# State sums of the first two batches as TensorE products, and the middle chain, router and experts in earlier slots

## The chip, the cores and the metric

One core of one Trainium2 chip runs the whole program. The metric is device time in microseconds, of which the median over runs is compared; lower is better.

## The reference

Per batch of 512 tokens with 128 features (8 batches), all in fp32: a layer norm and a Mamba block, a dense feed-forward layer, then a router with the two best of 8 experts.

```python
xz = x @ in_proj_w.T ; xin, z = split(xz)
xc = silu(conv(xin, 8 taps) + conv_b)
dt, B, C = split(xc @ x_proj_w.T)            # B, C: 16 states
delta = softplus(dt @ dt_proj_w.T + dt_proj_b)
h[t] = h[t-1] * exp(delta * A) + delta * B * xc   # scan over t, 16 states
y = sum over states (h * C) + xc * D_param
x = x + (y * silu(z)) @ out_proj_w.T
x = x + relu(layernorm(x) @ w1.T + b1) @ w2.T + b2
...
p = softmax(layernorm(x) @ router_w) ; keep and renormalise the top 2 -> cw
x = x + sum over experts e: cw[e] * silu(t @ w1[e]) @ w2[e]
```

## The kernel before

The features of a batch lie on the 128 partitions, its 512 tokens in the free dimension. There are nine units: batches 0 to 6 whole, and batch 7 as two halves of 256 tokens. All engines run the same software pipeline, written out by hand: rounds i from -2 to 11, each of 16 slots n, one slot per state of the scan. In round i (in this text "round i" is the one in which unit i is scanned) six stages work on six units: NORMS i+2, FRONT i+1 (convolution's activation, delta, z, B and C), SCAN i, MIDDLE i-1 (sum over states, output projection, feed-forward), EXPERT i-2 (router and experts) and TAIL i-3 (what of the experts reaches past slot 15: a list entry of 16 or more is slot minus 16 of the next round). `stages` (L52) gives them. Every engine takes its instructions in the order of the slots; what is not ready holds up all behind it.

Scan: in slot n TensorE broadcasts row B of state n+2 to all partitions (L425, three PSUM banks), VectorE multiplies it with u for state n+1 (`drive`, L729), then scans state n (L834). POOL multiplies the result with row C, which DMAs have spread over the partitions of hC (L960).

Sum over states: POOL issues in slots 8 and 12 two accumulating DMAs (L952), which add states 0 to 3 onto 4 to 7 and these onto 8 to 11. The rest is VectorE's in slot 0 of the next round: `sum_pairs` (L736), `sum_quad` (L741), `sum_total` (L748, L752), all between the scans of states 0 and 1. POOL then gates the sum (L973), TensorE projects it ("out", L373), VectorE forms x1 (L865).

TensorE's further work in a round is the list `turns` (L322), with the slot of each product, its stage and its bank of pG; before a product TensorE waits until the product before it in the list on the same bank has been read. Experts: `expert_hidden` (L443, six matmuls into pH0 and pH1, fp32r in three parts) at HIDDEN_AT, Silu by ScalarE (L575) at SILU_AT, `expert_out` (L453, 16 matmuls into the single bank pO) at OUT_AT; the weighing by cw at WEIGH_AT, by ScalarE (L543) for even experts, by VectorE (L806) for odd ones. The input of the experts is x3T in two parts, high by ScalarE (L615) and low by VectorE (L858), from the transposes t3 (L383) of the third normalisation (ScalarE, `normalise(3)`), which needs the residual (L908), its statistics, and POOL's `invert(3)`. The router: product (L367), `router_head` (L759, L761), exponent (L662), `router_tail` (L780 to L795), which ends with cw.

## Time and profile before

| | |
|---|---|
| Median of the runs before | 525.66 us (524.71 to 526.64) |
| The profiled execution | 529.21 us, span 527.4 us |
| TensorE busy | 435.6 us, 83% |
| VectorE busy | 419.9 us, 80% |
| ScalarE busy | 410.4 us, 78% |
| POOL busy | 367.7 us, 70% |
| Mean granted TensorE clock | 0.922 |

Durations by operation, whole units, as the page's groups and the timelines have them:

| Operation | us |
|---|---|
| Scan of one state on VectorE, L834 | 1.21, the next operation starts 1.13 after it |
| Drive on VectorE, L729 | 0.67 to 0.69 |
| Pair sum, quad sum, total on VectorE, L736, L741, L752 | 1.23, 0.69, 0.69 |
| hC on POOL, L960 | 1.27 |
| Output product, 16 matmuls, L453 | 1.95 |
| Hidden product, 6 matmuls, L443 | 1.56 |
| ffn, half of the tokens, 16 matmuls, L414 | 1.95 |
| Router product, 12 matmuls, L367 | 1.59 |
| Weighing of one expert, 4 operations: VectorE L806, ScalarE L543 | 1.10, 1.16 |
| Table load of ScalarE | 1.28 |
| Decay on ScalarE, L523 | 0.67, six in 3.8 |
| Normalisation on ScalarE, 4 operations, L530 | 1.64 |
| POOL's invert, L927 to L932 | 2.0 |

The page gives each engine's busy time, the groups of instructions by line and the chain of work that ended last, which wanders over all engines here (TensorE 40%, ScalarE 20%, VectorE 18%). The timelines list operations with start, duration, what they are, and in brackets how long the engine was idle before and who released it. The spans of successive TensorE operations overlap, as their ends are modelled and contain the pipeline's latency.

### The profile page before, as it was taken

How to read it: one execution, taken by the hardware profiler on the slowest of the kernel's cores; microseconds unless marked ns; L12 is line 12 of the kernel's file. 1: busy time of each engine (PE TensorE's matmuls, PEld its weight loads, DVE VectorE, ACT ScalarE, POOL GpSimd, SP SyncE). 2: the span in 40 equal slices, each digit the busy share in tenths (PEclk: the TensorE clock that was granted, in tenths of full speed). 3: DMA queues.
4: the chain of work that ended last, by engine and by line, in shares of the span. 5: the costliest groups of instructions: out<-in, count | busy, mean ns of one | idle time of the engine just before them, and what ended most of it. 6: DMA issues, size and time to landing. Idle time of an engine off the chain costs nothing.

```text
span 527.4 us, 7984 instructions
## 1 busy us (share of the span) xinstructions
PE 435.6 (83%) x2485; PEld 340.4 (65%) x2485; DVE 419.9 (80%) x837; ACT 410.4 (78%) x787; POOL 367.7 (70%) x409
## 2 busy tenths in 40 slices
PE   1776473686789988998889889978998998999896
PEld 0553152254567866787658676867796777888885
DVE  3366889998989799979998899899989668866331
ACT  3499766668499958995989789879985978875673
POOL 3465985997579757976788679877976775665221
PEclk9987657768689989998999999999998999999999
DMA  7652375066306540565046514651453063250000
GB/s 226 205 237 86 72 196 213 2 173 178 128 4 169 151 159 2 130 193 180 0 83 160 190 71 85 170 206 45 91 151 101 1 122 90 71 81 2 21 10 11
DMA packets 20810, 58.89 MB, mean 112 GB/s; under 512 B 2048, under 2 KB 13872, under 8 KB 15136
## 3 DMA queue, kind: packets, MB, share of 16 engines
q1 hardware_dynamic: 16640, 41.60, 22.7%
q0 software_dynamic: 4128, 16.78, 16.0%
q8 instruction: 20, 0.33, 0.3%
q14 instruction: 22, 0.18, 0.1%
HBM read 39.24 MB, written 2.36 MB: 79 GB/s over the span
## 4 chain that ended last, share of the span: by engine, by line
PE 40%; ACT 20%; DVE 18%; issue 9%; POOL 8%; DMA 4%; SPq 1%; POOLq 0%; DVEq 0%; ACTq 0%
PE pO L453 13%; PE pH L443 10%; ACT dA L523 6%; POOL hC L960 5%; PE pG L414 4%; PE pG L393 4%; DVE hs L834 3%; PE pG L422 3%; DMA hC<-hC 3%; DVE hC L736 2%; ACT L523 2%; PE pG L373 2%; DVE hC L741 2%; DVE ysum L748 2%; DVE pBC L729 2%
## 5 line engine op out<-in xcount | busy, mean ns | idle before, releaser
L960 POOL TENSOR_TENSOR hC<-hs,hC 128x512 f32<-128x512 f32 (+1 forms) x144 | 174.7, 1237 | 55.8 <-DVE hs L834 55.7
L834 DVE TENSOR_TENSOR_SCAN hs<-dA,pBC 128x512 f32<-128x512 f32 (+1 forms) x128 | 146.1, 1141 | 0.3
L453 PEld LDWEIGHTS pO<-m2w,hm 128*128 128x128 f32 x1024 | 123.8, 194 | 13.0 <-issue 11.2
L453 PE MATMUL pO<-m2w,hm 128*128 128x128 f32 x1024 | 128.9, 278 | 2.1 <-ACT ym L543 1.5
L443 PE MATMUL pH<-x3T,m1wp 128*128 128x512 f32 (+1 forms) x432 | 115.5, 404 | 9.3 <-ACT hm L575 9.2
L729 DVE TENSOR_TENSOR pBC<-u,pBC 128x512 f32<-128x512 f32 (+1 forms) x144 | 90.0, 626 | 33.0 <-PE pBC L425 32.6
L575 ACT ACTIVATE hm<-pH 128x512 f32<-128x512 f32 (+1 forms) x144 | 72.6, 548 | 39.4 <-PE pH L443 38.4
L443 PEld LDWEIGHTS pH<-x3T,m1wp 128*128 128x128 f32 x432 | 76.0, 196 | 29.3 <-ACT hm L575 11.5
L425 PE MATMUL pBC<-bc,sel 96*128 96x512 bf16 (+1 forms) x144 | 57.0, 401 | 45.2 <-DVE hs L834 43.7
L523 ACT ACTIVATE dA<-delta,negA 128x512 f32<-128x512 f32 (+1 forms) x144 | 84.5, 666 | 0.2
L940 POOL TENSOR_TENSOR xs<-xs,ym 128x512 f32<-128x512 f32 (+1 forms) x36 | 44.2, 1229 | 29.5 <-DVE ym L806 29.5
L425 PEld LDWEIGHTS pBC<-bc,sel 96*128 96x128 bf16 x144 | 14.5, 103 | 76.5 <-DVE hs L834 57.0
L393 PE MATMUL pG<-xnT,convw 128*128 128x512 f32 (+1 forms) x216 | 59.1, 426 | 4.2 <-ACT xnT L610 4.2
L806 DVE SCALAR_TENSOR_TENSOR ym<-pO,cw,ym 128x128 f32<-128x128 f32 x128 | 36.1, 342 | 32.0 <-PE pO L453 31.9
L393 PEld LDWEIGHTS pG<-xnT,convw 128*128 128x128 f32 x216 | 43.0, 213 | 13.0 <-ACT xn L598 5.1
L543 ACT ACTIVATE ym<-pO,cw 128x128 f32<-128x128 f32 x128 | 37.0, 376 | 6.6 <-PE pO L453 6.1
L422 PE MATMUL pG<-x2T,f1w 128*128 128x512 f32 (+1 forms) x72 | 36.3, 587 | 4.7 <-ACT hid L678 4.7
L414 PE MATMUL pG<-f2w,hid 128*128 128x128 f32 x256 | 33.6, 288 | 0.6 <-ACT hid L678 0.6
L414 PEld LDWEIGHTS pG<-f2w,hid 128*128 128x128 f32 x256 | 32.7, 203 | 2.1 <-ACT hid L678 1.8
L930 POOL TENSOR_TENSOR rstd<-vare,neghalf 128x4 f32<-128x4 f32 (+2 forms) x27 | 30.8, 1141 | 2.3
L530 ACT ACTIVATE xn<-xs,shift,rstd 128x128 f32<-128x128 f32 x64 | 26.6, 489 | 3.1 <-POOL shift L932 2.9
L973 POOL TENSOR_TENSOR ysum<-ysum,zs 128x512 f32<-128x512 f32 (+1 forms) x9 | 10.3, 1144 | 26.3 <-DVE ysum L752 26.3
(106 smaller groups left out, 654.8 us busy)
## 6 DMA issues: line engine op xcount, KB each, us to landing
hC<-crows SPq DMA_DIRECT2D x28, 1024.0 KB, 4.7
hC<-hC POOLq DMA_DIRECT2D x14, 1024.0 KB, 7.0
hC<-crows SPq DMA_DIRECT2D x8, 512.0 KB, 3.8
hC<-hC POOLq DMA_DIRECT2D x4, 512.0 KB, 5.3
out<-xs SPq DMA_DIRECT2D x7, 256.0 KB, 5.7
hid<-in_moe_w SPq DMA_DIRECT2D x1, 1024.0 KB, 6.3
m2w<-in_moe_w SPq DMA_DIRECT2D x1, 1024.0 KB, 6.7
xs<-in_x SPq DMA_DIRECT2D x2, 256.0 KB, 2.9
```

The source lines that it names most:

```text
L393: last = nc.tensor.matmul(wide(pg, b), convw[w][:, tap, :], xnT[a][:, tap:tap + length(b)], start=(k == 0), stop=(k == 3 * KC - 1))
L414: last = nc.tensor.matmul(tok(pg, part), hid[:, k, part * P:(part + 1) * P], f2w[:, k, :], start=(k == 0), stop=(k == HF - 1))
L422: nc.tensor.matmul(wide(pg, b), f1w[:, k * P:(k + 1) * P], wide(x2T, b), start=True, stop=True).then_inc(hid_mm, 1)
L425: nc.tensor.matmul(wide(bank, b), sel[:, row:row + 1].broadcast_to([BCP, P]), of(bc, b), start=True, stop=True).then_inc(done, 1)
L443: last = nc.tensor.matmul(wide(pH[f], b), m1wp[w][:, e, f * P:(f + 1) * P], wide(x3T[a], b), start=(k == 0), stop=(k == 2))
L453: last = nc.tensor.matmul(tok(pO, j), hm[:, (e % 2) * FE + f, j * P:(j + 1) * P], m2w[:, e, f, :], start=(f == 0), stop=(f == FE - 1))
L523: nc.scalar.activation(dA[:, n, 0:length(b)], of(delta, b), ACT.Exp, scale=negA[:, n:n + 1]).then_inc(dA_done, 1)
L575: nc.scalar.activation(hm[:, (e % 2) * FE + f, 0:length(b)], wide(pH[f], b), ACT.Silu).then_inc(silu_done, 1)
L729: nc.vector.tensor_tensor(wide(B_bank(b, n), b), of(u, b), wide(B_bank(b, n), b), ALU.mult).then_inc(dBx_done, 1)
L834: nc.vector.tensor_tensor_scan(hs[:, n % R_H, 0:length(scan)], dA[:, n, 0:length(scan)], wide(B_bank(scan, n), scan), carry[:, n:n + 1] if ...
L940: nc.gpsimd.tensor_tensor(xu(b), xu(b), ym[:, 1, 0:length(b)], ALU.add).then_inc(acc_done, 1)
L960: nc.gpsimd.tensor_tensor(hC[:, n, 0:length(scan)], hs[:, n % R_H, 0:length(scan)], hC[:, n, 0:length(scan)], ALU.mult).then_inc(hC_done, 1)
```

## The change

For units 0 and 1 (PE_SUMMED = 2) the sum over states is no longer made by accumulating DMAs and VectorE. TensorE multiplies each hC of a state with the identity and accumulates in the bank pH0 (unit 0) or pH1 (unit 1), which the experts don't use before round 2: state n-2 in slot n, the last two in slot 0 of the next round. VectorE then makes ysum in one operation from that bank.

In all rounds the middle chain (x2T, the four hidden products h0 to h3, ffn, residual, statistics, third normalisation) is one or two slots earlier, t3 is in slot 14 of the same round instead of slot 1 of the next, the high part of x3T in slot 15, its low part in slot 0, the router's product in slot 1, its head in slot 2, exponent in slot 3, tail in slot 4. All four lists of the experts are two slots earlier.

```diff
+PE_SUMMED = 2
...
+        def added(b):
+
+            return b - PE_SUMMED + 1
...
-                        if b >= 1 and q < 2:
-                            sp.wait_ge(quad_added[q], 16 * b)
+                        if 1 <= b <= PE_SUMMED:
+                            sp.wait_ge(sum_mm, NS * (b - 1) + 4 * q + 4)
+                        elif b >= 1 and q < 2:
+                            sp.wait_ge(quad_added[q], 16 * added(b - 1))
...
-        HIDDEN_AT = [2, 4, 6, 8, 10, 12, 14, 16]
-        SILU_AT = [3, 5, 7, 9, 11, 13, 15, 17]
-        OUT_AT = [5, 7, 9, 11, 13, 15, 17, 19]
+        HIDDEN_AT = [0, 2, 4, 6, 8, 10, 12, 14]
+        SILU_AT = [1, 3, 5, 7, 9, 11, 13, 15]
+        OUT_AT = [3, 5, 7, 9, 11, 13, 15, 17]
...
-        WEIGH_AT = [6, 8, 10, 12, 14, 16, 18, 20]
+        WEIGH_AT = [4, 6, 8, 10, 12, 14, 16, 18]
...
-        FFN_AT = (12, 12, 13, 13)
+        FFN_AT = (10, 10, 11, 11)
...
-            turns = [("t3", (1,), EXPERT, 1, x3T_done, 1, 1), ("out", (2,), MIDDLE, 1, x1_done, 1, 1),
-                     ("delta", (3,), FRONT, 0, delta_read, 1, 1), ("router", (4,), EXPERT, 1, rlog_done, 1, 1),
-                     ("z", (5,), FRONT, 0, zs_done, 1, 1), ("t2", (6,), MIDDLE, 1, x2T_done, 1, 1),
-                     ("bc", (7,), FRONT, 0, glim_done, 1, 1), ("h0", (7,), MIDDLE, 1, hid_done, HF, 1),
-                     ("h1", (8,), MIDDLE, 1, hid_done, HF, 2), ("h2", (9,), MIDDLE, 1, hid_done, HF, 3),
-                     ("h3", (10,), MIDDLE, 1, hid_done, HF, 4), ("ffn", FFN_AT, MIDDLE, 1, res_done, 1, 1),
-                     ("t1", (12,), NORMS, 0, xnfull_done, 1, 1), ("conv", CONV_AT, NORMS, 0, xc_done, 1, 1)]
+            turns = [("router", (1,), EXPERT, 1, rlog_done, 1, 1), ("out", (2,), MIDDLE, 1, x1_done, 1, 1),
+                     ("delta", (3,), FRONT, 0, delta_read, 1, 1), ("z", (5,), FRONT, 0, zs_done, 1, 1),
+                     ("t2", (5,), MIDDLE, 1, x2T_done, 1, 1), ("h0", (6,), MIDDLE, 1, hid_done, HF, 1),
+                     ("bc", (7,), FRONT, 0, glim_done, 1, 1),
+                     ("h1", (7,), MIDDLE, 1, hid_done, HF, 2), ("h2", (8,), MIDDLE, 1, hid_done, HF, 3),
+                     ("h3", (9,), MIDDLE, 1, hid_done, HF, 4), ("ffn", FFN_AT, MIDDLE, 1, res_done, 1, 1),
+                     ("t1", (12,), NORMS, 0, xnfull_done, 1, 1), ("t3", (14,), MIDDLE, 1, x3T_done, 1, 1),
+                     ("conv", CONV_AT, NORMS, 0, xc_done, 1, 1)]
...
+            def sum_state(b, n):
+                pe.wait_ge(hC_done, b * NS + n + 1)
+                nc.tensor.matmul(wide(pH[b], b), ident[:, :], hC[:, n, 0:length(b)], start=(n == 0),
+                                 stop=(n == NS - 1)).then_inc(sum_mm, 1)
+
+            def sum_states(st, n):
+
+                if st[SCAN] is not None and st[SCAN] < PE_SUMMED and n >= 2:
+                    sum_state(st[SCAN], n - 2)
+                if st[MIDDLE] is not None and st[MIDDLE] < PE_SUMMED and n == 0:
+                    sum_state(st[MIDDLE], NS - 2)
+                    sum_state(st[MIDDLE], NS - 1)
...
                 for f in range(FE):
+                    if b * NE + e == 0 and f < PE_SUMMED:
+                        pe.wait_ge(ysum_done, 2 * f + 2)
...
                         b, m = state_at(st, m)
                         if b is not None:
                             broadcast_B(b, m)
+                    sum_states(st, n)
...
+            def sum_from_pe(b):
+                dve.wait_ge(sum_mm, NS * (b + 1))
+                if b >= 1:
+                    dve.wait_ge(out_mm, b)
+                nc.vector.scalar_tensor_tensor(out=wide(ysum, b), in0=of(xc, b), scalar=vec[:, V_D:V_D + 1],
+                                               in1=wide(pH[b], b), op0=ALU.mult, op1=ALU.add).then_inc(ysum_done, 2)
...
-                    if n == 0 and middle is not None:
+                    if n == 0 and middle is not None and middle < PE_SUMMED:
+                        sum_from_pe(middle)
+                    elif n == 0 and middle is not None:
                         sum_quad(middle, 2)
                         sum_total(middle, 2)
                         sum_pairs(middle, 3)
                         sum_quad(middle, 3)
                         sum_total(middle, 3)
-                    if n == 1 and expert is not None:
+                    if n == 0 and expert is not None:
                         dve.wait_ge(x3hi_done, expert + 1)
...
+                    if n == 2 and expert is not None:
+                        router_head(expert)
                     if n == 2 and middle is not None:
                         dve.wait_ge(out_mm, middle + 1)
...
-                    if scan is not None and n in (8, 12):
+                    if scan is not None and scan >= PE_SUMMED and n in (8, 12):
```

Not printed: on ScalarE the high part of x3T moves from slot 1 of the next round to slot 15, the router's exponent from 5 to 3, the second normalisation from 5 to 4, x2T from 6 to 5, the four Relu from slots 7 to 10 to slots 6 to 9, the third normalisation from 15 to 13. On VectorE the third gathering moves from 15 to 13, the residual with its statistics from 14 to 12, the router's tail from 5 to 4. On POOL `invert(3)` moves from 15 to 13. The counts of the remaining waits of `sum_pairs`, `sum_quad` and `sum_total` follow `added`.

## Rows read from the trace of the kernel before

**Rows 1.** Windows, rounds 1 to 5, 7, 8, and what follows; busy time with instruction count.

```profile
core 0: us, PE busy (x) PEld busy (x) DVE busy (x) ACT busy (x) POOL busy (x), PEclk, DMA share, GB/s
75.50:121.20 45.70, 30.55 (x104) 19.10 (x104) 42.78 (x64) 29.18 (x47) 36.15 (x36) 0.73 0.45 135
121.20:179.60 58.40, 47.60 (x243) 36.01 (x243) 50.26 (x94) 46.98 (x87) 43.44 (x43) 0.85 0.44 129
179.60:235.10 55.50, 50.95 (x297) 39.93 (x297) 50.52 (x96) 47.77 (x91) 43.16 (x44) 0.97 0.37 109
235.10:291.00 55.90, 50.91 (x296) 40.37 (x295) 50.59 (x96) 47.72 (x91) 43.11 (x44) 0.97 0.40 112
291.00:342.80 51.80, 47.94 (x296) 38.29 (x295) 48.27 (x92) 45.33 (x86) 41.24 (x44) 1.00 0.45 129
...
393.10:439.50 46.40, 43.14 (x283) 35.90 (x282) 34.99 (x88) 36.67 (x78) 32.05 (x52) 0.96 0.33 80
439.50:476.80 37.30, 34.37 (x238) 29.47 (x237) 30.30 (x77) 30.00 (x64) 24.24 (x33) 1.00 0.33 71
476.80:527.40 50.60, 42.83 (x325) 38.84 (x324) 18.22 (x64) 28.97 (x75) 14.65 (x25) 1.00 0.04 12
```

**Rows 2.** Timeline of VectorE, slots 0 and 1 of round 3; start, duration, what.

```profile
184.23 0.68 DVE L741 TENSOR_TENSOR hC<-hC 128x512 f32<-128x512 f32 x1
184.94 1.67 DVE L748 SCALAR_TENSOR_TENSOR ysum<-xc,vec,hC 128x512 f32<-128x512 f32 x1
...
188.51 0.69 DVE L752 TENSOR_TENSOR ysum<-ysum,hC 128x512 f32<-128x512 f32 x1
...
190.84 0.67 DVE L858 TENSOR_TENSOR x3T<-pG,x3T 128x512 fp32r<-128x512 f32 x1
```

**Rows 3.** Timeline of TensorE, slots 0 to 2 of round 3.

```profile
185.30 1.56 PE L443 MATMUL pH<-x3T,m1wp 128*128 128x512 f32 x6
...
190.99 0.39 PE L425 MATMUL pBC<-bc,sel 96*128 96x512 bf16 x1 [1.66 <-DVE hs L834]
```

**Rows 4.** Timeline of VectorE, the first and the last sum of unit 0.

```profile
77.14 1.23 DVE L736 TENSOR_TENSOR hC<-hC 128x1024 f32<-128x1024 f32 x1 [0.28 <-DMA hC<-hC]
...
84.71 0.69 DVE L752 TENSOR_TENSOR ysum<-ysum,hC 128x512 f32<-128x512 f32 x1
```

**Rows 5.** Timeline of TensorE, fp32 products of 128x512 in rounds 1 and 3; hidden product, round 2.

```profile
108.20 2.07 PE L422 MATMUL pG<-x2T,f1w 128*128 128x512 f32 x2 [0.35 <-ACT hid L678]
...
137.63 2.91 PE L443 MATMUL pH<-x3T,m1wp 128*128 128x512 f32 x6
...
209.37 1.02 PE L404 MATMUL pG<-xc,xbcw 128*96 128x512 f32 x2
...
210.24 1.02 PE L422 MATMUL pG<-x2T,f1w 128*128 128x512 f32 x2
...
219.21 1.13 PE L422 MATMUL pG<-x2T,f1w 128*128 128x512 f32 x2
```

**Rows 6.** Timelines of ScalarE and VectorE, exponent, tail and first weighing, rounds 3, 6.

```profile
202.71 0.21 ACT L662 ACTIVATE rexp<-rlog 128x32 f32<-128x32 f32 x1
...
207.88 1.16 ACT L543 ACTIVATE ym<-pO,cw 128x128 f32<-128x128 f32 x4
...
202.95 0.45 DVE L780 TENSOR_TENSOR pdif<-rexp 128x256 f32<-128x256 f32 x1 [0.56 <-ACT rexp L662]
...
204.89 1.21 DVE L791 SCALAR_TENSOR_TENSOR tsafe<-rsum,tsum 128x4 f32<-128x4 f32 x1
...
206.34 1.02 DVE L795 TENSOR_TENSOR cw<-topp,tinv 128x32 f32<-128x32 f32 x1
...
366.91 0.16 DVE L791 SCALAR_TENSOR_TENSOR tsafe<-rsum,tsum 128x4 f32<-128x4 f32 x1
```

**Rows 7.** Timelines of TensorE and ScalarE, second half of ffn and third normalisation, round 3.

```profile
227.80 1.95 PE L414 MATMUL pG<-f2w,hid 128*128 128x128 f32 x16
...
239.71 1.64 ACT L530 ACTIVATE xn<-xs,shift,rstd 128x128 f32<-128x128 f32 x4
```

More of the change, by code:

```diff
@@ L644, in body @@
                         nc.scalar.activation(wide(reld, front), wide(pG[BANK["delta"]], front), ACT.Relu, bias=bias).then_inc(delta_read, 1)
-                    if middle is not None and n == 6:
+                    if middle is not None and n == 5:
                         act.wait_ge(t2_mm, middle + 1)
@@ L672, in body @@
                         normalise_input(norms)
-                    if middle is not None and 7 <= n < 7 + HF:
-                        k = n - 7
+                    if middle is not None and 6 <= n < 6 + HF:
+                        k = n - 6
                         act.wait_ge(hid_mm, middle * HF + k + 1)
@@ L690, in body @@
                         gate(st, front)
-                    if middle is not None and n == 15:
+                    if middle is not None and n == 13:
                         act.wait_ge(t2_mm, middle + 1)
                         normalise(3, middle, xn2, xu(middle))
+                    if middle is not None and n == 15:
+                        act.wait_ge(t3_mm, middle + 1)
+                        if middle >= 1:
+                            act.wait_ge(ehid_mm, middle * NE * FE)
+                        nc.scalar.activation(wide(x3T[0], middle), wide(pG[BANK["t3"]], middle), ACT.Copy).then_inc(x3hi_done, 1)
             rounds(body)
@@ L820, in body @@
                         statistics(2, middle, wide(x1, middle))
-                    if n == 0 and middle is not None:
+                    if n == 0 and middle is not None and middle >= PE_SUMMED:
                         sum_pairs(middle, 2)
@@ L824, in body @@
                         gather(0, norms)
-                    if middle is not None and n == 15:
+                    if middle is not None and n == 13:
                         gather(3, middle)
@@ L839, in body @@
                         gather(2, middle)
-                    if n == 5 and expert is not None:
+                    if n == 4 and expert is not None:
                         router_tail(expert)
@@ L849, in body @@
                             weigh(b, e)
-                    if n == 0 and middle is not None:
+                    if n == 0 and middle is not None and middle < PE_SUMMED:
+                        sum_from_pe(middle)
+                    elif n == 0 and middle is not None:
                         sum_quad(middle, 2)
@@ L904, in body @@
                         split([w[:, :] for w in zw], inw[:, D:2 * D], zw_split)
-                    if n == 14 and middle is not None:
+                    if n == 12 and middle is not None:
                         dve.wait_ge(ffn_mm, middle + 1)
@@ L950, in body @@
                         if k == 1:
-                            pool.wait_ge(quad_added[0], 16 * (scan + 1))
+                            pool.wait_ge(quad_added[0], 16 * added(scan))
                         nc.gpsimd.dma_start(hC[:, n - 4:n, 0:length(scan)], hC[:, n - 8:n - 4, 0:length(scan)],
@@ L995, in body @@
                         nc.gpsimd.tensor_tensor(of(u, front), of(delta, front), of(xc, front), ALU.mult).then_inc(u_done, 1)
-                    if n == 15 and middle is not None:
+                    if n == 13 and middle is not None:
                         invert(3, middle)
```

19 lines of the change are left out of this document (6 added, 13 removed).

## The prediction

> **What bounds the kernel now.** I read, in this order, the windows by round, and then the timelines of all engines through one full round, with the durations by operation in the table above for what repeats. A round is counted from the B broadcast that TensorE issues in slot 15 (it feeds slot 1 of the next round). [rows 1] shows two things. The full rounds 3 and 4 take 55.5 and 55.9 us with VectorE busy 50.5 and TensorE busy 51, so neither engine has more than 5 us to spare; rounds 5 to 7 get lighter (51.8 down to 46.4) as the half units come in. Rounds 1 and 2 are different: in round 1 TensorE is busy 30.6 of 45.7 us at a mean clock of 0.73, and VectorE 42.8.
>
> Inside round 3 (it starts at 179.6) the binding changes hands. From the start to about 29.5 us later VectorE and ScalarE lead: the sums over states hold VectorE [rows 2], and TensorE fills that time with the hidden product of expert 7, the t3 transposes and the output product of expert 6, standing idle only 1.66 us before the broadcast at 190.99 [rows 3]. From then on TensorE leads, with hardly a gap, until the round ends.
>
> **Sums on TensorE (rounds 0 and 1).** Removed per unit: two POOL DMA issues (0.88 us of POOL each) with their 7 us landings, and on VectorE two pair sums, two quad sums and two totals. At the boundary 0 to 1 these hold VectorE from 77.14 to 85.40 [rows 4], less one scan of 1.13: 7.1 us. Added: one operation of some 0.7 us that reads PSUM. What is late next is TensorE: the last two identity products wait for POOL's last two hC, then 0.9 us each, while VectorE can already scan state 0. I take a gain of 4 us at this boundary, with bounds 7 (TensorE on time) and 1 (half clock and conv products ahead of them). The same at the boundary 1 to 2, where the block is the same length. The price: 32 fp32 products of 128x512. One such product is two matmuls; it spans 1.02 to 1.13 us at the full clock and 2.07 at the lower level of 1.2 GHz, and two such products in a row start 0.87 apart [rows 5]. Round 1 gets 16 of them, 14 to 18 us at the full clock, in a round where TensorE has 15 us free. So TensorE becomes nearly the bound of round 1, and I charge 4 us there, bounds 0 and 15 (all at the lower level). Round 0 has no experts and no middle chain; products of 1 to 2 us fit beside scans that come every 1.7 us or more; POOL gains two issues; zero, bounds -2 and +4. Net of the sums: -4 us. The loads of C rows wait for sum_mm instead of quad_added: SP's queue is not later than before.
>
> The clock: behind the idle stretch of the boundary 1 to 2 the six matmuls of a hidden product took 2.91 us; with work ahead of them they take 1.56 [rows 3, 5]. More work in rounds 0 and 1 should raise the 0.73. The Trainium skill ("TensorE: Matmul & The Clock Gate", section "What's actually happening") says that the throttled state is the default and that activity releases it; by it the charge of 4 us for round 1 would fall to about 0 and the first rounds would bring 8. It cuts the other way in the later rounds, where this change adds idle time: the six products of expert 0 at the lower level in every round would cost 1.3 us more each.
>
> **Experts two slots up (rounds 2 to 8).** In the steady state nothing is gained by naming an earlier slot: before and after there is one hidden product in each even slot and one output product in each odd slot. What matters is what stands where VectorE is blocked, and when the weights cw exist, since expert 0 can't be weighed (nor expert 1's output product issued, single pO) before cw. I walk the new order through round 3, start = 0, with durations of the old round.
> 1. Broadcast, drive, pair sum and scan of state 0 take until 3.3; quad, total, pairs, quad, total 4.9 (184.23 to 189.1) [rows 2], until 8.2; x3T low part 0.67, until 8.9. TensorE meanwhile has conv 1.4, output 1.8, conv 2.1 and broadcasts: done at 5.7. Then it is at hidden product 0, which waits for x3T low. Before, hidden product 7 and output product 6 filled this; now 3.2 us are idle.
> 2. Hidden 0 1.4, broadcast, router 1.35, output 7 1.9: 13.8. VectorE weighs 7 (1.1) and only then takes the router's head (0.4): 15.3. The out product now waits for that head (same bank): 16.4, hidden 1: 17.8, its Silu 18.4.
> 3. ScalarE: table load 1.28, six decays 3.8, Abs and Relu 1.2, rexp: 24.9. Before: 202.71 - 179.6 = 23.1 [rows 6]. Router tail 4.4 (202.95 to 207.36) [rows 6]: 29.3. ScalarE stands in slot 4 at the weighing of expert 0, which waits for cw, done at 30.4. Before it ended at 209.04 - 179.6 = 29.4 [rows 6]. So cw is not two slots earlier but 1 us later.
> 4. From there TensorE leads. Before, it needed 55.5 - 29.4 = 26.1 us to the next start. Now hidden 7 (1.4), output 5 (1.8) and t3 (0.5) also stand before that point: 3.7 us.
> 5. t3 has moved from slot 17 to slot 14, the ffn products only by two slots. From the end of ffn to the end of the third normalisation the old round took 229.6 to 241.3, 11.7 us [rows 7]. At the least the chain is residual 0.7, statistics 0.9, drive, gather and scan 2.2, POOL's hC 1.3, invert 1.9, normalise 1.6 = 8.6; VectorE's wait for the broadcast behind output 4 makes it 9.4. TensorE has output 4, t1, hidden 6, output 5 and broadcasts, 6.4 us, to cover it. It waits 3.0 us in slot 14 with conv, hidden 7 and the next broadcast queued behind, and VectorE waits for that broadcast.
> Sum: 30.4 + 26.1 + 3.7 + 3.0 = 63.2, against 55.5: +7.7. Some durations in the chain shrink where engines are idler (the link of the router tail at L791 takes 0.16 in round 6 against 1.21 [rows 6], the first total 1.1 at 348.6 against 1.67): less 1.7. I take +6 for each of rounds 3 and 4, bounds 0 and +9.
> Rounds 5 to 7 are shorter now since VectorE and TensorE have less work in them; the chain above loses less (half of conv, of some decays): I take +7 each, bounds 0 and +10. Round 8 has half units in the middle chain: +3. Round 2 has no sums on VectorE and no expert 7 before it, which is 4.8 us off the chain; with 63.2 - 4.8 = 58.4 it stays at its 58.4: 0.
> After the last scan (50.6 us [rows 1]) two effects meet: 3.2 us of the full unit's expert work have left, but x1 of the last unit now waits for output 7 (1.9), weighing (1.1) and router head (0.4), and the ffn is latency bound there. I take +3, bounds -4 and +5.
>
> Sum: -4 + 2 x 6 + 3 x 7 + 3 + 3 = +35. On the profiled execution: span 527.4 + 35 = 562.4; the execution was 529.2, so 564.2; the median of the runs is 3.55 below it: 560.7, and from the median itself 525.66 + 35 = 560.7.
>
> **The rivals.**
> A, faster, 514: the waits of steps 1, 2 and 5 stay hidden, rounds 3 to 8 keep their length since the same work stands in each of them, and what counts is the start: 6 us at each of two boundaries and no charge for TensorE, and some 0 after. 525.7 - 12 = 513.7. It decides at one place: whether x3T low is written before TensorE is through with conv and output 6, at 5.7 us after the start of a round. For it: the some 5 us of idle time that each engine has in a full round [rows 1], which could soak up small waits; against it: the VectorE block of 4.9 us stands ahead of x3T in its program.
> B, a third of it, 536: the chain of steps 1 to 4 is absorbed and only the t3 wait stays: 6 rounds (2 to 7) at 3 us, less 4 at the start, -4 in the end from work that went earlier: 525.7 + 18 - 8 = 536.
> C, more, 576: as forecast, but the added idle time also lowers the clock: 2.91 - 1.56 = 1.3 us [rows 3, 5] in each of six rounds, the first rounds' charge at its upper half (7 us instead of 4), and rounds 5 to 7 at 1.7 more each: 560.7 + 7.8 + 3 + 5 = 576.5.
> D, the sums don't do what they should: TensorE waits in slot n for hC of state n-2, so POOL's lag now also holds up the broadcasts. It would show as VectorE waiting for broadcasts in rounds 0 and 1. From 4 us up it eats the gain; alone, with the experts neutral: 527, no change.
>
> **How the numbers follow.** Forecast 0.44, C 0.17, B 0.22, A 0.13, D 0.04. Forecast 560.7. The range leaves out A and little on the upper side: 528 to 584. By a bound of 0.3% (what a measurement of this kernel can tell from no change): slower is the forecast, B and C, 0.83; same D, 0.04; faster A, 0.13.
>
> **What would show it.** In the profile after: rounds 3 and 4 at 61 to 63 us; TensorE idle some 3 us ahead of hidden product 0 until VectorE's x3T low part, and some 3 us ahead of t3 until the third normalisation; VectorE waiting for output 7, for the exponent of the router's logits and for the first broadcast of a round; the mean clock of round 1 above 0.8 and its length at 46 or less; the first ysum at some 81. Wrong would be: full rounds still at 55 to 56 us, cw ending before 27 us into a round, or t3 without a wait.

## The result, and the profile after

| | before | after |
|---|---|---|
| median of the runs | 525.18 us (522.68 to 526.64) | 654.04 us (651.86 to 655.52) |
| ratio, 95% interval | 1 | 1.2456 [1.2396, 1.2517] |
| profiled span | 527.4 us | 652.5 us |

The kernel became 129 us slower where 35 were forecast; the direction was right, and the time lies far outside the range.

Windows of the kernel after, cut as in [rows 1]: rounds 1 to 6, a line each, the last bound to within 1 us.

```profile
core 0: us, PE busy (x) PEld busy (x) DVE busy (x) ACT busy (x) POOL busy (x), PEclk, DMA share, GB/s
75.70:121.80 46.10, 34.06 (x130) 18.57 (x129) 36.10 (x63) 33.63 (x56) 36.35 (x38) 0.97 0.23 92
121.80:189.80 68.00, 56.88 (x279) 42.52 (x277) 43.38 (x87) 48.83 (x90) 42.08 (x42) 0.89 0.27 78
189.80:267.20 77.40, 61.35 (x296) 48.00 (x295) 50.75 (x96) 50.13 (x93) 44.00 (x43) 0.80 0.28 83
267.20:340.20 73.00, 57.04 (x297) 44.57 (x297) 51.13 (x96) 46.41 (x89) 43.93 (x43) 0.88 0.30 91
340.20:416.00 75.80, 60.47 (x296) 47.61 (x295) 50.20 (x92) 48.04 (x89) 42.77 (x43) 0.80 0.30 88
416.00:487.00 71.00, 56.15 (x291) 45.75 (x291) 47.45 (x92) 41.45 (x87) 40.16 (x44) 0.79 0.28 78
```

Rounds 3 and 4 take 77.4 and 73.0 us against 55.5 and 55.9 in [rows 1], with the same number of instructions, and VectorE's busy time is the same to 0.6 us. TensorE is busy 6 to 10 us longer for the same work, at a mean clock of 0.80 and 0.88 against 0.97. The loss is thus of two kinds: longer waits, on all engines, and TensorE at the lower clock behind its own. What lies ahead of round 1 lost nothing: the first operation that writes ysum, of unit 0, stands at 79.68, before at 80.12.

The first operation of each unit that writes ysum (L748 before; in the kernel after L784, from TensorE's sum, for units 0 and 1, and L773 from unit 2 on) is a mark that every kernel here has, once a round; the distance from unit 2 to unit 3 measures round 3. Distances between these marks, in us (the last: to the end of the span):

| | unit 0 to 1 | 1 to 2 | 2 to 3 | 3 to 4 | 4 to 5 | 5 to 6 | 6 to 7 | 7 to 8 | to the end |
|---|---|---|---|---|---|---|---|---|---|
| before | 48.1 | 56.7 | 55.5 | 55.9 | 52.2 | 49.6 | 45.0 | 37.3 | 46.9 |
| after | 50.8 | 63.3 | 77.4 | 72.9 | 75.8 | 71.2 | 61.0 | 46.2 | 54.2 |
| longer by | 2.7 | 6.6 | 21.9 | 17.0 | 23.6 | 21.6 | 16.0 | 8.9 | 7.3 |

Rounds 3 to 6 are longer by 17 to 24 us and round 7 by 16, where the prediction had 6 or 7; round 2, forecast at 0, by 6.6. Round 1 is longer too, although VectorE has no sums by pairs in it any more: near its end TensorE waits ahead of t3, which the prediction looked for in later rounds only.

```profile
120.73 1.09 PE L360 MATMUL pG<-ident,xn 128*128 128x128 f32 x4 [3.83 <-ACT xn L555]
```

The waits of the kernel after: engine, line, what it waited for; total us, times, longest.

```profile
ACT hm L600 <- PE pH L467: 125.5, 40, 10.4
...
DVE ym L838 <- PE pO L477: 89.1, 36, 5.2
...
DVE pBC L754 <- PE pBC L434: 75.4, 40, 7.6
...
PE pG L360 <- ACT xn L555: 39.8, 18, 3.8
...
PE pH L467 <- DVE x3T L892: 26.4, 8, 5.2
```

VectorE and ScalarE wait for TensorE's products, and TensorE waits for the third and second normalisation (L555) and for the low part of x3T. Round 4 of the kernel after, from its start at 267.24 to 340.19, first on TensorE:

```profile
277.23 2.93 PE L467 MATMUL pH<-x3T,m1wp 128*128 128x512 f32 x6 [4.09 <-DVE x3T L892]
...
280.05 2.92 PE L376 MATMUL pG<-rwp,x3T 128*128 128x8 f32 x12
282.82 3.76 PE L477 MATMUL pO<-m2w,hm 128*128 128x128 f32 x16
...
288.13 1.16 PE L382 MATMUL pG<-outw,ysum 128*128 128x128 f32 x8 [1.26 <-DVE rlog L793]
...
297.62 0.96 PE L410 MATMUL pG<-xnT,zw 128*128 128x512 f32 x3 [1.65 <-ACT reld L664]
299.91 0.80 PE L360 MATMUL pG<-ident,xn 128*128 128x128 f32 x4 [1.34 <-ACT xn L555]
301.97 3.75 PE L477 MATMUL pO<-m2w,hm 128*128 128x128 f32 x16 [1.26 <-ACT ym L568]
...
316.75 1.13 PE L431 MATMUL pG<-x2T,f1w 128*128 128x512 f32 x2 [1.32 <-ACT hid L698]
...
330.44 2.02 PE L477 MATMUL pO<-m2w,hm 128*128 128x128 f32 x16 [1.11 <-ACT ym L568]
...
336.21 0.63 PE L360 MATMUL pG<-ident,xn 128*128 128x128 f32 x4 [3.53 <-ACT xn L555]
```

and on VectorE:

```profile
267.67 0.70 DVE L754 TENSOR_TENSOR pBC<-u,pBC 128x512 f32<-128x512 f32 x1 [7.65 <-PE pBC L434]
...
276.49 0.68 DVE L892 TENSOR_TENSOR x3T<-pG,x3T 128x512 fp32r<-128x512 f32 x1
...
286.62 1.12 DVE L838 SCALAR_TENSOR_TENSOR ym<-pO,cw,ym 128x128 f32<-128x128 f32 x4 [4.16 <-PE pO L477]
...
297.71 0.80 DVE L812 TENSOR_TENSOR pdif<-rexp 128x256 f32<-128x256 f32 x1 [2.20 <-ACT rexp L682]
...
300.41 0.19 DVE L827 TENSOR_TENSOR cw<-topp,tinv 128x32 f32<-128x32 f32 x1
```

TensorE waits ahead of hidden product 0, ahead of "out" for the router's head, and ahead of t3: the three waits that the prediction named. But it waits as well ahead of z, t2, output product 1 (which its step 3 had wait for cw), h3 and output product 5, and all of its waits of over half a microsecond in this round come to 15.6 us. Behind the wait of 4.09 us the six matmuls of hidden product 0 take 2.93 us, against 1.56 in [rows 3], the router's twelve 2.92, against 1.59 in a full round of the experiment sums_only below, and output product 7 takes 3.76, against 1.95. The windows show the clock of this stretch, and of one a few us on, when TensorE had been busy:

```profile
277.00:287.00 10.00, 9.63 (x36) 8.09 (x36) 4.10 (x7) 1.77 (x3) 3.46 (x3) 0.52 0.40 131
290.00:296.00 6.00, 5.58 (x30) 3.78 (x29) 5.52 (x21) 5.85 (x9) 3.10 (x6) 1.00 0.00 0
```

So the products behind the wait ran close to the lower of the two levels, 1.2 GHz, and those from 290 on at 2.4. The Trainium skill ("TensorE: Matmul & The Clock Gate", "What's actually happening") calls the throttled state the default that activity releases. This trace agrees, with 0.52 behind the wait and 1.00 after work.

### The profile page after: what moved, and what is told of

It reads as the page before. It is cut to its first block and busy times, and to the rows that moved or that the text cites. A ratio compares the mean times of both kernels' runs of the same rounds, so it can differ in the third digit from the quotient of the medians.

```text
span 652.5 us, 8093 instructions
## 1 busy us (share of the span) xinstructions
PE 505.6 (77%) x2549; PEld 388.8 (60%) x2549; DVE 408.6 (63%) x827; ACT 414.4 (64%) x787; POOL 363.6 (56%) x405
## 5 line engine op out<-in xcount | busy, mean ns | idle before, releaser
L477 PE MATMUL pO<-m2w,hm 128*128 128x128 f32 x1024 | 151.9, 309 | 18.7 <-ACT ym L568 18.0
L477 PEld LDWEIGHTS pO<-m2w,hm 128*128 128x128 f32 x1024 | 144.9, 222 | 31.9 <-issue 31.0
L467 PE MATMUL pH<-x3T,m1wp 128*128 128x512 f32 (+1 forms) x432 | 127.8, 437 | 26.4 <-DVE x3T L892 26.4
L467 PEld LDWEIGHTS pH<-x3T,m1wp 128*128 128x128 f32 x432 | 84.4, 216 | 50.3 <-DVE x3T L892 28.8
L974 POOL TENSOR_TENSOR xs<-xs,ym 128x512 f32<-128x512 f32 (+1 forms) x36 | 41.5, 1151 | 80.1 <-DVE ym L838 80.1
L402 PE MATMUL pG<-xnT,convw 128*128 128x512 f32 (+1 forms) x216 | 62.9, 445 | 4.2 <-ACT xnT L635 2.4
L360 PE MATMUL pG<-ident,xn 128*128 128x128 f32 x96 | 18.1, 314 | 39.9 <-ACT xn L555 39.8
L360 PEld LDWEIGHTS pG<-ident,xn 128*128 128x128 f32 x96 | 12.1, 157 | 48.1 <-issue 47.6
L445 PE MATMUL pH<-hC,ident 128*128 128x512 f32 x64 | 34.2, 621 | 2.3 <-POOL hC L994 2.3
L698 ACT ACTIVATE hid<-pG,vec 128x512 f32<-128x512 f32 (+1 forms) x36 | 23.0, 638 | 16.1 <-PE pG L431 16.1
```

What stands on the lines that cost most here:

```text
L402: last = nc.tensor.matmul(wide(pg, b), convw[w][:, tap, :], xnT[a][:, tap:tap + length(b)], start=(k == 0), stop=(k == 3 * KC - 1))
L467: last = nc.tensor.matmul(wide(pH[f], b), m1wp[w][:, e, f * P:(f + 1) * P], wide(x3T[a], b), start=(k == 0), stop=(k == 2))
L477: last = nc.tensor.matmul(tok(pO, j), hm[:, (e % 2) * FE + f, j * P:(j + 1) * P], m2w[:, e, f, :], start=(f == 0), stop=(f == FE - 1))
L974: nc.gpsimd.tensor_tensor(xu(b), xu(b), ym[:, 1, 0:length(b)], ALU.add).then_inc(acc_done, 1)
```

## The experiments

Ratios are to the kernel before, run on the same chip. Not all kernels ran on one chip, so a difference of two medians can lie up to 3 us beside the one that the ratios give; the table at the end goes by ratios. The full rounds of the table at the end are the distances between the marks of units 2, 3 and 4.

**Taking the change apart.** The kernel before with the sums of the change (sum_state, sum_from_pe and the counts of `added`), every slot as before:

```diff
+PE_SUMMED = 2
...
+                    sum_states(st, n)
...
+                    if n == 0 and middle is not None and middle < PE_SUMMED:
+                        sum_from_pe(middle)
```

> The kernel before with only the sums over states of units 0 and 1 moved to TensorE; all slots as before. The forecast's account of this part (-4 us, bounds -12 and +8): 517 to 525 us, most likely 521. Rival D of the prediction (POOL's lag holds up the broadcasts): 525 or more. If this part, against the forecast, were the source of the loss in the changed kernel (654 us), it would come out over 600; the timelines of the changed kernel speak against that, as its first two boundaries lie where they did before.

515.68 us, ratio 0.9811 [0.9766, 0.9856]: 10 us faster than before, and the fastest kernel of this study. The mark of unit 1 stands 43.45 us behind that of unit 0 (before 48.1). Its rounds 1 and 2:

```profile
76.70:120.00 43.30, 38.30 (x136) 20.66 (x135) 36.04 (x64) 32.81 (x52) 34.27 (x34) 0.92 0.27 100
120.00:171.00 51.00, 47.63 (x254) 34.97 (x253) 42.86 (x86) 46.92 (x87) 42.32 (x45) 0.97 0.36 104
```

In [rows 1] they take 45.7 us at a clock of 0.73 and 58.4 at 0.85.

The opposite, the new schedule without the sums:

```diff
-PE_SUMMED = 2
+PE_SUMMED = 0
```

> The changed kernel with PE_SUMMED = 0: all slots as changed, every sum over states by accumulating DMAs and VectorE as before. If the slots carry the whole loss, it is at least as slow as the changed kernel, 650 to 680 us: two more rounds have the sums on VectorE ahead of the low part of x3T (round 1 has no experts, so only round 2 gets the long form, some 14 us more by the difference of round 2 and round 4 in the changed kernel). If the two parts hurt each other, it would be under 640.

Ratio 1.2563 [1.2477, 1.2649], some 660 us. The schedule alone carries the whole loss. Against the kernel after that is 0.011 more (6 us), with intervals that overlap, so what the sums bring under the new schedule stays open.

**Undoing single waits of the walk**, from the kernel after. First VectorE's low part of x3T, moved ahead of the sums:

```diff
+                    if n == 0 and expert is not None:
+                        dve.wait_ge(x3hi_done, expert + 1)
+                        nc.vector.tensor_tensor(wide(x3T[1], expert), wide(pG[BANK["t3"]], expert), wide(x3T[0], expert).bitcast(FP32),
+                                                ALU.subtract).then_inc(x3T_done, 1)
                     if n == 0 and middle is not None and middle >= PE_SUMMED:
                         sum_pairs(middle, 2)
```

> The changed kernel with one instruction of VectorE moved: the low part of x3T ahead of the sums in slot 0, and ahead of the scan of state 0. Step 1 of the prediction (hidden product 0 waits for x3T behind the sums) says that TensorE's wait of 4.1 us per round goes, and with it the stretch at the lower clock behind it (hidden 0, router and output 7 took 2.7, 2.7 and 3.6 us where they take 1.56, 1.59 and 1.95): up to 8 us in each of 5 full rounds, 605 to 625. If the wait is hidden by a later one (the router's exponent, cw), the gain is under 10 us: 644 or more.

623.9 us, ratio 1.186 [1.1831, 1.189]: 30 us less, the wait ahead of hidden product 0 gone.

Then 16 useless matmuls on TensorE inside that wait, whose results nobody reads:

```diff
+                if e == 0 and b >= 1 and b < NU - 1:
+                    pe.wait_ge(silu_done, b * NE * FE - 1)
+                    for k in range(FILL):
+                        nc.tensor.matmul(pH[0][:, :], convw[0][:, 0, :], convw[1][:, 0:4, :], start=True, stop=True)
                 if e == 0:
                     pe.wait_ge(x3T_done, b + 1)
```

> The changed kernel with 16 matmuls of 128x512 without use (some 3.7 us) put on TensorE ahead of hidden product 0 in rounds 3 to 9, where it otherwise waits for x3T. They fill the wait and leave it as long as it is. If the lower clock behind the wait is a large part of the loss (4.5 us a round for hidden 0, router and output 7, 1.5 more for output 1 at another wait): 625 to 640. If the clock is a by-product and the waits alone set the round: 650 or more.

634.32 us, ratio 1.2032 [1.1971, 1.2093]: 20 us less from work that does nothing but keep TensorE busy.

```profile
265.60 3.83 PE L461 MATMUL pH<-convw 128*128 128x512 f32 x16
269.89 1.67 PE L472 MATMUL pH<-x3T,m1wp 128*128 128x512 f32 x6 [0.46 <-DVE x3T L897]
```

Hidden product 0 starts 10.0 us into the round, as in the kernel after, but takes 1.67 us. The waits for the normalisations (t1, t2 and t3) are untouched by it (PE pG L361 waits 39.8 us in all, as in the kernel after). The lower clock behind the wait is a cost of its own.

The router's head ahead of the weighing of expert 7, on top of low_first:

```diff
+                    if n == 2 and expert is not None:
+                        router_head(expert)
                     for b, e in experts_at(WEIGH_AT, n, st):
                         if e not in ACT_WEIGHS:
                             weigh(b, e)
```

> The changed kernel with two moves on VectorE: the low part of x3T ahead of the sums (as in low_first, 624 us) and, in slot 2, the router's head ahead of the weighing of expert 7. Step 2 of the prediction (out waits for the head, which stands behind output product 7 and its weighing) says that TensorE's wait ahead of out (2.7 us in a round of low_first, with hidden product 1 at the lower clock behind it, 2.7 us for 1.5) shrinks by 3 to 4 us in each of 6 rounds: 600 to 610. If weighing 7 is late anyway and x1 behind it sets the pace: over 618.

611.18 us, ratio 1.1621 [1.159, 1.1652]: 13 us less. t3 behind the conv products, alone and on top of low_head:

```diff
-                     ("t1", (12,), NORMS, 0, xnfull_done, 1, 1), ("t3", (14,), MIDDLE, 1, x3T_done, 1, 1),
-                     ("conv", CONV_AT, NORMS, 0, xc_done, 1, 1)]
+                     ("t1", (12,), NORMS, 0, xnfull_done, 1, 1), ("conv", CONV_AT, NORMS, 0, xc_done, 1, 1),
+                     ("t3", (15,), MIDDLE, 1, x3T_done, 1, 1)]
```

> The changed kernel with t3 in slot 15 behind the convolution's products and nothing else moved. The same step alone: 18 to 30 us less than the changed kernel, 624 to 636. If one wait only takes the place of another while x3T low stays behind the sums: over 644.

613.56 us, ratio 1.1689 [1.1635, 1.1742]: 40 us from one entry of a list, more than expected.

> As low_head, and t3 in slot 15 behind the convolution's products instead of in slot 14 ahead of them. Step 5 of the prediction (TensorE stands at t3 with the convolution, hidden product 7 and the next broadcast behind it; 3.5 to 5 us a round in the changed kernel) says another 3 to 5 us in each of 6 rounds less than low_head: by 18 to 30 us. If ScalarE's high part of x3T, now later, only passes the wait on to slot 0: under 8 us.

612.78 us, ratio 1.1631 [1.1576, 1.1685]: the three together give no more than two of them. The waits of low_head_t3 say why:

```profile
DVE x3T L855 <- ACT x3T L718: 43.5, 9, 7.2
```

In low_head this wait was 8.3 us. With t3 late, the high part of x3T is late, and the low part, now ahead of the sums and of the scan, holds up VectorE for it. Two cures that work alone exclude each other. The wait moved, as the second case of the expectation had it, and not the one I expected.

Two more on top of t3_late. The router's product and head behind "out" and x1 (on VectorE the two lines of `router_head` change places with those of x1):

```diff
-            turns = [("router", (1,), EXPERT, 1, rlog_done, 1, 1), ("out", (2,), MIDDLE, 1, x1_done, 1, 1),
+            turns = [("out", (2,), MIDDLE, 1, x1_done, 1, 1), ("router", (2,), EXPERT, 1, rlog_done, 1, 1),
```

> t3_late with the router's product and VectorE's reading of its logits behind the out product and x1. Theory (out waits 1.3 us for the head in each round and its chain to ffn and t3 sets the end): 598 to 608 us, no TensorE wait ahead of out. Rival (logits, exponent and weights cw come later by x1 and the router product, some 2 us a round, and expert 0's weighing sets the pace): 613 to 628.

599.26 us, ratio 1.1376 [1.1336, 1.1417]: 14 us from a step made later (16 by the ratios), and TensorE's wait ahead of "out", 9.2 us in t3_late, is gone. And the fillers of fill_clock, with the same lines:

> After with t3 behind conv (t3_late) and with 16 useless matmuls ahead of hidden product 0 in rounds 3 to 9. Theory (the low clock behind the wait for x3T is a cost of its own, 20 us in fill_clock, and stands in another place than t3's wait): 590 to 600 us and hidden product 0 at 1.6 us. Rival (with t3 late the wait ahead of hidden 0 is shorter or has moved, so the fillers only take TensorE's time): 608 or more.

596.13 us, ratio 1.1331 [1.1302, 1.136]: again 17 us for useless work (19 by the ratios).

**The experts' lists.** The kernel after with the four lists as before:

```diff
-        HIDDEN_AT = [0, 2, 4, 6, 8, 10, 12, 14]
+        HIDDEN_AT = [2, 4, 6, 8, 10, 12, 14, 16]
...
-        WEIGH_AT = [4, 6, 8, 10, 12, 14, 16, 18]
+        WEIGH_AT = [6, 8, 10, 12, 14, 16, 18, 20]
```

> The changed kernel with the four lists of the experts as before (hidden products from slot 2, output products from slot 5); the middle chain, t3, router and its head and tail stay at their new places. Step 4 of the prediction says the experts' own move puts 3.2 us of TensorE work a round ahead of the point where VectorE waits for it, and takes it from where VectorE's sums used to cover it: the sums are covered again by hidden 7 and output 6, expert 0 is weighed a slot after cw. If the move of the experts carries the loss: 520 to 560. If it is the router's and the middle chain's move (out behind the head, t3 in slot 14): over 600.

633.85 us, ratio 1.2062 [1.2033, 1.209]: only 20 us of the loss. Now hidden product 7, in slot 0, is what ScalarE's high part waits for (34.7 us in all), and in a full round TensorE waits 4.64 us ahead of t3. So most of the loss doesn't hang on the experts, which the walk had at its centre. With t3 behind conv besides, by the lines of t3_late:

> After with the four lists of the experts as before and t3 behind the conv products in slot 15; what is left of the schedule change is the middle chain, the router two slots further up with head, exponent and tail, and t3 two slots earlier. Theory (t3 ahead of conv is the costly move in experts_back too: 4.6 us of wait and 8 us at the first broadcast in a round): at least 60 us below experts_back, 540 to 575 us. Rival (ScalarE's high part of x3T, which now waits in slot 15 for hidden product 7 of slot 0 of the next round, holds up ScalarE and the next round): over 590, with ScalarE's waits for that product of 30 us and more in total.

599.43 us, ratio 1.1396 [1.1365, 1.1427]: 34 us less, where at least 60 were expected, and far above 540 to 575. It is the rival's time, but not its mark: ScalarE's waits for hidden product 7 come to 14.2 us, not 30. Something that neither theory named was left, and what remained of the change was the middle chain and the router.

**The middle chain.** sums_only with the middle chain alone at its new slots, t3, router and experts as before:

```diff
-                     ("z", (5,), FRONT, 0, zs_done, 1, 1), ("t2", (6,), MIDDLE, 1, x2T_done, 1, 1),
-                     ("bc", (7,), FRONT, 0, glim_done, 1, 1), ("h0", (7,), MIDDLE, 1, hid_done, HF, 1),
+                     ("z", (5,), FRONT, 0, zs_done, 1, 1), ("t2", (5,), MIDDLE, 1, x2T_done, 1, 1),
+                     ("h0", (6,), MIDDLE, 1, hid_done, HF, 1), ("bc", (7,), FRONT, 0, glim_done, 1, 1),
...
-        FFN_AT = (12, 12, 13, 13)
+        FFN_AT = (10, 10, 11, 11)
...
-                    if middle is not None and n == 15:
+                    if middle is not None and n == 13:
                         act.wait_ge(t2_mm, middle + 1)
                         normalise(3, middle, xn2, xu(middle))
```

> sums_only with the middle chain alone at its new slots (t2 and h0 to h3 one slot further up, ffn, residual, third statistics and normalisation two); t3 stays at slot 1 of the next round, router at 4, experts as before. Theory (the loss sits in the places of t3, router and experts, where TensorE's queue waits; the middle chain is only carried along): 510 to 525 us, no TensorE wait for the third normalisation, full rounds of 50 to 57 us. Rival (the middle chain itself is the costly move, since hidden layers and ffn now wait for their ScalarE reads closer behind the second normalisation): over 540, with TensorE waits ahead of t2 and h2 of 1.3 us and more in each round.

563.55 us, ratio 1.0711 [1.0667, 1.0756]: 0.090 above sums_only, some 47 us, for moves that I had priced at nothing. The rival of this expectation has the time, and its wait ahead of t2, but ahead of the hidden layers TensorE waits 0.42 us at most in this round. (The ScalarE, VectorE and POOL steps of the chain move as in the change.) The timeline of TensorE in a full round of sums_only:

```profile
244.50 0.96 PE L409 MATMUL pG<-xnT,zw 128*128 128x512 f32 x3 [0.88 <-ACT reld L668]
245.29 1.95 PE L476 MATMUL pO<-m2w,hm 128*128 128x128 f32 x16
...
247.29 0.60 PE L359 MATMUL pG<-ident,xn 128*128 128x128 f32 x4
```

and of middle_up, the same place (ahead of it hidden product 1, for a comparison further down):

```profile
246.93 1.65 PE L466 MATMUL pH<-x3T,m1wp 128*128 128x512 f32 x6
...
255.51 0.95 PE L409 MATMUL pG<-xnT,zw 128*128 128x512 f32 x3 [0.87 <-ACT reld L668]
257.81 0.63 PE L359 MATMUL pG<-ident,xn 128*128 128x128 f32 x4 [1.34 <-ACT xn L554]
258.27 3.58 PE L476 MATMUL pO<-m2w,hm 128*128 128x128 f32 x16
```

In sums_only output product 1 stands between z and t2 and covers the second normalisation; t2 doesn't wait. In middle_up t2 comes first and waits 1.34 us, right behind z's own wait, and the output product behind it takes 3.58 us instead of 1.95, at a granted clock of 0.54 (from 258.2 to 261.9). Two parts of middle_up alone. t2_up takes its lines of `turns`, the second normalisation and the ScalarE reads that belong to them, and leaves FFN_AT and all behind it as before:

> sums_only with only the second normalisation, t2 and h0 to h3 (and their ScalarE reads) one slot further up; ffn, residual and third statistics stay at their old slots. Theory (t2's transposes, now right behind z in slot 5, stand ahead of output product 1 and wait for a normalisation that ScalarE has not finished; that wait and the lower clock behind it are most of middle_up's 48 us): 550 to 565 us, TensorE waiting some 1.3 us ahead of t2 in each full round. Rival (it is the ffn and the third normalisation two slots up): 515 to 530.

542.12 us, ratio 1.0328 [1.0283, 1.0374], 27 us above sums_only by the ratios (0.0517 x 525). It lies between what theory and rival had. TensorE waits 1.34 us ahead of t2, as in middle_up. ffn_up does the other half, one slot up:

```diff
-        FFN_AT = (12, 12, 13, 13)
+        FFN_AT = (11, 11, 12, 12)
...
-                    if middle is not None and n == 15:
+                    if middle is not None and n == 14:
                         act.wait_ge(t2_mm, middle + 1)
                         normalise(3, middle, xn2, xu(middle))
```

> sums_only with only the ffn products, the residual, the third statistics and the third normalisation one slot further up; t2 and h0 to h3 stay at their old slots. Theory (t2's place is what costs): 512 to 522 us. Rival (ffn right behind h3, which it then waits for, and an earlier residual cost): 530 or more.

538.31 us, ratio 1.0245 [1.0209, 1.0282], 23 us above sums_only. Neither the move of t2 nor that of ffn is the source alone: each half costs, and 27 + 23 is close to the 47 of both (where the ffn is two slots up). A full round of ffn_up, first TensorE and then VectorE:

```profile
274.07 2.02 PE L422 MATMUL pG<-f2w,hid 128*128 128x128 f32 x16 [1.90 <-ACT hid L702]
275.93 1.95 PE L476 MATMUL pO<-m2w,hm 128*128 128x128 f32 x16
...
277.92 1.13 DVE L837 SCALAR_TENSOR_TENSOR ym<-pO,cw,ym 128x128 f32<-128x128 f32 x4 [3.27 <-PE pO L476]
```

The first ffn product waits for ScalarE's last Relu, the output product queued behind it is late, and VectorE waits 3.27 us for it.

**The router.** middle_up with the router's product behind "out" in slot 2, head in 2, exponent in 3, tail in 4:

```diff
-            turns = [("t3", (1,), EXPERT, 1, x3T_done, 1, 1), ("out", (2,), MIDDLE, 1, x1_done, 1, 1),
-                     ("delta", (3,), FRONT, 0, delta_read, 1, 1), ("router", (4,), EXPERT, 1, rlog_done, 1, 1),
+            turns = [("t3", (1,), EXPERT, 1, x3T_done, 1, 1), ("out", (2,), MIDDLE, 1, x1_done, 1, 1), ("router", (2,), EXPERT, 1, rlog_done, 1, 1),
+                     ("delta", (3,), FRONT, 0, delta_read, 1, 1),
```

> middle_up with the router's product at slot 2 behind out, the reading of its logits in slot 2 behind x1, the exponent in slot 3 and the tail in slot 4; t3 stays at slot 1 and the experts where they were. Theory (an earlier router costs nothing, and the 36 us between middle_up and back_t3 lie in t3 and x3T's high part of slot 15): 558 to 570 us. Rival (the router's exponent in slot 3, ahead of the second normalisation, delays t2 further): 580 or more, with TensorE's wait ahead of t2 over 2 us.

589.06 us, ratio 1.1217 [1.1181, 1.1253]: 27 us above middle_up; the rival's time, though not by its mark (t2 waits 1.03 us, not over 2). The timeline of TensorE in a full round:

```profile
255.12 1.50 PE L374 MATMUL pG<-rwp,x3T 128*128 128x8 f32 x12 [0.78 <-DVE x L897]
256.48 1.64 PE L465 MATMUL pH<-x3T,m1wp 128*128 128x512 f32 x6
...
265.06 1.26 PE L408 MATMUL pG<-xnT,zw 128*128 128x512 f32 x3 [2.03 <-ACT reld L667]
...
267.35 1.09 PE L358 MATMUL pG<-ident,xn 128*128 128x128 f32 x4 [1.03 <-ACT xn L553]
```

The router's product now waits for x1 (same bank), and it stands ahead of hidden product 1. That one starts 11.3 us behind the mark of the round (245.21), in middle_up 7.5 (246.93, mark 239.41). ScalarE waits for it ahead of its Silu, in front of the six decays:

```profile
257.46 1.30 ACT L598 ACTIVATE hm<-pH 128x512 f32<-128x512 f32 x2 [3.04 <-PE pH L465]
```

In middle_up this wait is 0.67 us. The decays and the Relu of delta, for which z waits, are later by as much: z starts 19.9 us behind the mark and not 16.1, and waits 2.03 us where it waited 0.87.

**The ladder.** The kernels in one order, from the sums alone to the whole change:

| kernel | what it adds | ratio | added, x 525 us | full rounds |
|---|---|---|---|---|
| sums_only | sums of units 0, 1 on TensorE | 0.9811 | -10 | 53.1, 53.1 |
| middle_up | t2, hidden layers, ffn, third normalisation up | 1.0711 | +47 | 59.3, 58.3 |
| router_up | router, exponent, tail up | 1.1217 | +27 | 61.8, 61.6 |
| back_t3 | router ahead of "out", t3 from slot 1 to slot 15 before | 1.1396 | +9 | 64.5, 64.7 |
| experts_back | t3 ahead of conv | 1.2062 | +35 | 68.1, 68.2 |
| after | experts two slots up | 1.2456 | +21 | 77.4, 72.9 |

The sum is +129. No rung of the schedule is free, and none of them takes more than 47 us of the 139 that the schedule costs. The price of a rung holds for this order: t3's place was worth 40 us from the kernel after (t3_late) and nothing behind low_head. The rung of back_t3 has two moves in it, and router_after_out gave 14 us for one of them, so how they share its 9 us is open. How the loss shows in the profiles of the two ends, first sums_only:

```profile
span 514.3 us, 8093 instructions
...
PE 449.6 (87%) x2549; PEld 342.5 (67%) x2549; DVE 403.5 (78%) x827; ACT 411.1 (80%) x787; POOL 362.6 (70%) x405
```

and the kernel after:

```profile
span 652.5 us, 8093 instructions
...
PE 505.6 (77%) x2549; PEld 388.8 (60%) x2549; DVE 408.6 (63%) x827; ACT 414.4 (64%) x787; POOL 363.6 (56%) x405
```

The same 8093 instructions; 138.2 us more, of which 56.0 are TensorE busy longer with the same 2549 matmuls (the lower clock) and 82.2 are TensorE idle.

## Why the prediction was wrong

**Sums.** Right in sign, undersized: -10 by sums_only, forecast -4, within the bounds of its terms. The charge of 4 us for round 1 wasn't there: the round got 2.4 us shorter, at a clock of 0.92 for 0.73. The sum that went by the Trainium skill ("TensorE: Matmul & The Clock Gate", "What's actually happening"), 8 us for the first rounds, was nearer.

**Steps 1 and 2 of the walk.** They happened. Low part of x3T forecast 8.9 us after the start of the round, ended 9.9 after it (276.49 + 0.68 - 267.24); wait ahead of hidden 0 forecast 3.2, found 4.09. From there the order is as walked, but the hidden product, the router's and output product 7 each took nearly twice as long, at a clock of 0.52. The head ended 20.8 us into the round, not 15.3. This was rival C's effect, priced at 1.3 us a round for one hidden product; fill_clock, with 20 us over seven rounds, gives 2.9. I had asked only what the product right behind the wait costs, and not the router's and output product 7 behind it.

**Step 3.** Exponent forecast to end at 24.9, found 30.4 (297.46 + 0.22 - 267.24); weights cw 29.3, found 33.4 (300.41 + 0.19 - 267.24). The delay of the head, 5.5 us, came through to the exponent and, since the tail took 2.9 us and not 4.4, as 4.1 us to cw.

**Step 4 is the step that failed.** It says that from the weighing of expert 0 on TensorE leads and needs the old 26.1 us plus 3.7 of moved products. From 301.82, where that weighing ended, to 340.19 it was 38.4, against 26.1 + 3.7 + 3.0 = 32.8 with step 5: 5.6 of the 9.8 us by which round 4 exceeds the walk, the other 4.2 lying ahead of it. The rows of this stretch show 4.4 of the 5.6: output product 1 takes 3.75 us and not 1.95, TensorE waits 1.32 us for ScalarE's Relu and not 0.40, 1.11 ahead of output product 5, and 0.5 more ahead of t3 than forecast. The old 26.1 were a schedule in which each product's operand was ready by the time its turn came, or nearly (the 0.40 us are its longest wait for a Relu). The change moved t2, the four hidden layers and ffn up in TensorE's queue, while what they wait for (ScalarE's normalisation and Relu, behind the same decays as before) did not come sooner. I priced this move at nothing, under "from there TensorE leads", and named no work that hides it. middle_up measures it at 47 us, t2_up and ffn_up show the two places. It isn't among the rivals either. These are prices in a kernel with router and experts at their old slots; what the same moves take within the whole change wasn't measured. Round 3, at 77.4 us, was not walked like round 4.

**The router's move** was walked on its way to cw (1 us later) and in the wait of "out" for its head (step 2), not for what stands behind it. router_up shows 27 us for it.

**Step 5.** The wait was right in place and size: 3.0 forecast, 3.53 found, and VectorE waits for the broadcast behind it. Its price was 3 us a round, some 20 in all; t3_late and back_t3 measure 40 and 35. The step named what queues behind t3 (conv, hidden 7, the broadcast), but its price was TensorE's wait alone. VectorE stands at the start of the next round (7.65 us above, 5.26 a round later, 1.57 in round 3 before), and everything after it in that round is later. Nor was it priced in round 1, where t3 waits 3.83 us: the marks of units 0 and 1 lie 50.8 us apart in the kernel after, 44.6 in t3_late, 43.5 in sums_only.

**Discounts.** The walk gave 63.2, and I made 61.5 of it, since some durations shrink where engines are idler. The round was 73.0. The link of the router's tail did shrink (0.16 us at 300.00), the first total (L773) did not and took 1.67 us in rounds 3 to 5. Waits that weren't in the walk belonged on top, and the discount went the other way.

**Rounds 2 and 8, and the end.** Round 2 was forecast at 0, found 6.6, and in sums_only, without the schedule, it is 12.8 us shorter than in the kernel after. Round 8 and what follows the last scan were forecast at +3 each; the distances 7 to 8 and to the end are longer by 8.9 and 7.3 us.

**The range** ended at 584 with rival C. Its upper end allowed the walk to be wrong in the size of what it named, and nothing for what it didn't walk.

## What to carry to other kernels

Here two engines were each over 90% busy in a full round, and an instruction moved up in an in-order queue past its operand cost its wait, the waits of all that was queued behind it, and the lower clock of TensorE after it: in such a kernel, price each moved entry by when its operand is ready, not only those on the chain that you follow. The five rungs of the schedule added between 2.5 and 9 us each to a full round, and single cures from the other end don't add up (low_head_t3). The part of the change that removed work (sums_only) was worth having without the rest: 515.7 us, 2% under the kernel before.

## What the runs showed of the hardware

Useless matmuls in a wait made the kernel 20 us faster (fill_clock against after) and 17 us faster (t3_fill against t3_late): the fillers take 3.8 us of TensorE in each of seven rounds, but inside a wait, and what comes behind the wait runs at the full clock (hidden product 0 in 1.67 us instead of 2.93).

The first total of a sum takes 1.65 us beside a POOL operation on 128x512 and 0.75 without one. The timeline of VectorE in middle_up, the totals of units 4 and 5:

```profile
297.67 1.65 DVE L772 SCALAR_TENSOR_TENSOR ysum<-xc,vec,hC 128x512 f32<-128x512 f32 x1
...
355.30 0.75 DVE L772 SCALAR_TENSOR_TENSOR ysum<-xc,vec,hC 128x512 f32<-128x512 f32 x1
```

and of POOL at these places:

```profile
296.99 1.79 POOL L1002 TENSOR_TENSOR xs<-xs,b2all 128x512 f32<-128x512 f32 x1
...
353.33 0.73 POOL L1002 TENSOR_TENSOR xs<-xs,b2all 128x256 f32<-128x256 f32 x1
```

And in ffn_up the total of unit 1, TensorE's sum, of which VectorE reads one input from PSUM, with POOL's operation beside it:

```profile
125.89 1.29 POOL L1002 TENSOR_TENSOR xs<-xs,b2all 128x512 f32<-128x512 f32 x1
...
125.99 0.75 DVE L783 SCALAR_TENSOR_TENSOR ysum<-xc,vec,pH 128x512 f32<-128x512 f32 x1 [3.24 <-issue]
```

At 297.67 both operations overlap, for 1.1 us, and both are longer (1.65 for 0.75, 1.79 for 1.29); at 355.30 POOL's has ended 1.24 us earlier. In ffn_up POOL's covers VectorE's whole 0.75 us, and neither is longer. The Trainium skill ("GPSIMD Engine Reference", "Specifications") says that POOL shares its SBUF interfaces with VectorE and contends with VectorE's instructions of two SBUF inputs; the rows agree, the case with PSUM among them. So where POOL works beside it, a sum read from PSUM saves, by these rows, 0.9 us at the total and 0.5 us on POOL on top of the adds that it replaces. No run was made for this alone.
